# First attention: scores as plain fp32 products over 64 rows, two heads at a time, instead of stacked high and low parts

## The diff under test

`QT` and `KT` get a second buffer for the next pair, and the scores read them directly, each head from its own 64 rows, as plain fp32 products. `Q2`, `KH`, `KL`, the rounding copies and GpSimd's subtractions go. The scores of both heads are issued together at the start of a step, alternating between the banks of `S[0]` and `S[1]`, followed by the two masks; they wait for both exponentials of the step before. On VectorE the copies of the transposed probabilities and the emptying of G now follow the second maximum of a step instead of the first.

```diff
-        QT = sb("QT", [P, N])
-        KT = sb("KT", [P, N])
-        Q2 = sb("Q2", [P, 2, 2, N], F32R)
-        KH = sb("KH", [P, 2, 2, N], F32R)
-        KL = sb("KL", [P, 2, 2, N], F32R)
+        QT = sb("QT", [P, 2, N])
+        KT = sb("KT", [P, 2, N])
...
-            def scores(j, u, i, h):
+            def scores(j, u, i):
                 s = 2 * BT * j + BT * u + i
                 if i == 0:
-                    pe.wait_ge(part_dve if h else part_act, (2 * j + u + 1) * 3)
-                    pe.wait_ge(q_split, (2 * j + u) * 2 + h + 1)
-                    pe.wait_ge(k_split, (2 * j + u) * 4 + 2 * h + 2)
-                if i == GT and h == 0:
+                    pe.wait_ge(g_act, A_FIRST + (2 * j + u) * A_PAIR - A_PAIR + copied(FILLS, "k", "act"))
+                    pe.wait_ge(g_dve, DVE0 + D_FIRST + (2 * j + u) * D_PAIR - D_PAIR + copied(FILLS, "k", "dve"))
+                if i == GT:
                     pe.wait_ge(ot_scaled, 2 * (2 * j + u) + 2)
-                pe.wait_ge(exp_ready, EXP0 + 2 * s - 1 + h)
+                pe.wait_ge(exp_ready, EXP0 + 2 * s)
                 for a, b in blocks_of(i):
-                    for part in (KH, KL):
-                        nc.tensor.matmul(S[h][:, a * P:b * P], Q2[:, u, h, i * P:(i + 1) * P],
-                                         part[:, u, h, a * P:b * P], start=part is KH,
-                                         stop=part is KL and b != i + 1)
-                nc.tensor.matmul(S[h][:, i * P:(i + 1) * P], ident_bf[:, :], causal[:, :],
-                                 start=False, stop=True).then_inc(scores_ready, 1)
+                    for h in range(2):
+                        nc.tensor.matmul(S[h][:, a * P:b * P], QT[OWN[h], u, i * P:(i + 1) * P],
+                                         KT[OWN[h], u, a * P:b * P], start=True, stop=b != i + 1)
+                for h in range(2):
+                    nc.tensor.matmul(S[h][:, i * P:(i + 1) * P], ident_bf[:, :], causal[:, :],
+                                     start=False, stop=True).then_inc(scores_ready, 1)
...
-                        scores(j, u, i, 0)
+                        scores(j, u, i)
...
                         turn(j, u, i, 0)
-                        scores(j, u, i, 1)
                         if i == 2:
                             turn_rinv(2 * j + u, 1)
                         sum_values(j, u, i)
...
-            for n in range(3):
-                part(n, 0, copied(FIRST, "q" if n == 0 else "k", "act"), copied(FIRST, "k", "dve"))
...
-                        if i in PART_ACT:
-                            n = PART_ACT.index(i)
-                            part(n, 1 - u, A_FIRST + (2 * j + u) * A_PAIR + copied(FILLS, "q" if n == 0 else "k", "act"),
-                                 D_FIRST + (2 * j + u) * D_PAIR + copied(FILLS, "k", "dve"))
...
-                            if h == 0:
+                            if h == 1:
                                 copy_runs(j, u, i)
-                            if h == 0 and who == "dve":
+                            if h == 1 and who == "dve":
...
-            split(0, 0)
             with pool.Fori(0, NP // 2) as j:
                 for u in range(2):
                     widen(2 * j + u)
-                    split(1 - u, 2 * j + u + 1)
```

More of the change, by code:

```diff
@@ L274, in attention_a @@
         g_dve = sem("g_dve")
[L275 to L278, removed]
         y_added = sem("y_added")
@@ L290, in attention_a @@
         HI, LO = slice(0, HD), slice(HD, P)
[L291 to L297, removed]
+        OWN = (HI, LO)
         def g_before(fills, n, eng):
@@ L304, in copied @@
             return g_before(fills, max(n + 1 for n in range(len(fills)) if fills[n][0] == kind), who)
-        PART_ACT = [2, 4, 6]
-        PART_DVE = [3, 4, 5]
         def ev_count(i):
@@ L320, in attention_a @@
         EXP0 = 2
+        DVE0 = D_PAIR
         def load_all(block):
@@ L401, in _ @@
             pe.sem_inc(summed, ONE)
+            pe.sem_inc(g_dve, DVE0)
             pe.wait_ge(pair_loaded[0], 32)
@@ L405, in _ @@
                 pe.wait_ge(g_act, g_before(FIRST, n, "act"))
-                pe.wait_ge(g_dve, g_before(FIRST, n, "dve"))
+                pe.wait_ge(g_dve, DVE0 + g_before(FIRST, n, "dve"))
                 pair_fill(kind, half, 0, 0)
@@ L476, in _ @@
                         pe.wait_ge(g_act, A_FIRST + (2 * j + u) * A_PAIR + g_before(FILLS, i, "act"))
-                        pe.wait_ge(g_dve, D_FIRST + (2 * j + u) * D_PAIR + g_before(FILLS, i, "dve"))
+                        pe.wait_ge(g_dve, DVE0 + D_FIRST + (2 * j + u) * D_PAIR + g_before(FILLS, i, "dve"))
                         if kind == "y":
@@ L502, in _ @@
                 pe.wait_ge(g_act, A_FIRST + NP * A_PAIR)
-                pe.wait_ge(g_dve, D_FIRST + NP * D_PAIR + half)
+                pe.wait_ge(g_dve, DVE0 + D_FIRST + NP * D_PAIR + half)
                 pair_fill("y", half, 1, PAIRS - 1)
@@ L508, in _ @@
                     pe.wait_ge(x_added, g - 3)
-                pe.wait_ge(g_dve, D_FIRST + NP * D_PAIR + max(0, g - NG + 3))
+                pe.wait_ge(g_dve, DVE0 + D_FIRST + NP * D_PAIR + max(0, g - NG + 3))
                 for k in range(GT):
@@ L518, in empty_act @@
             if kind in "qk":
-                nc.scalar.activation(dst[:, half * GC:(half + 1) * GC], G[:, :], ACT.Copy,
+                nc.scalar.activation(dst[:, par, half * GC:(half + 1) * GC], G[:, :], ACT.Copy,
                                      scale=SCALE_QK if kind == "q" else 1.0).then_inc(g_act, 1)
@@ L612, in empty_dve @@
                 elif kind == "k":
-                    nc.vector.tensor_copy(KT[:, half * GC:(half + 1) * GC], G[:, :]).then_inc(g_dve, 1)
+                    nc.vector.tensor_copy(KT[:, par, half * GC:(half + 1) * GC], G[:, :]).then_inc(g_dve, 1)
                 else:
@@ L621, in _ @@
                     empty_dve(kind, half, 0, 0, 0)
[L622 to L629, removed]
             dve.wait_ge(bu_loaded, 16)
@@ L667, in _ @@
                                                     op=ALU.max, axis=AX.X, negate=True).then_inc(max_ready, 1)
-                            if h == 0:
+                            if h == 1:
                                 copy_runs(j, u, i)
-                            if h == 0 and who == "dve":
+                            if h == 1 and who == "dve":
                                 dve.wait_ge(proj_ready, len(FIRST) + (2 * j + u) * BT + i + 1)
-                                if kind == "k":
-                                    dve.wait_ge(k_split, (2 * j + u + 1) * 4)
-                                    dve.wait_ge(part_act, (2 * j + u + 1) * 3)
                                 if kind == "y":
-                                    dve.wait_ge(g_dve, D_FIRST + (2 * j + u) * D_PAIR + g_before(FILLS, i, "dve"))
+                                    dve.wait_ge(g_dve, DVE0 + D_FIRST + (2 * j + u) * D_PAIR + g_before(FILLS, i, "dve"))
                                 empty_dve(kind, half, 1 - u, j, u)
@@ L682, in _ @@
                             scale_output(2 * j + u, 1)
[L683 to L686, removed]
             J = NP // 2
@@ L693, in _ @@
                 dve.wait_ge(proj_ready, len(FIRST) + NP * BT + half + 1)
-                dve.wait_ge(g_dve, D_FIRST + NP * D_PAIR + half)
+                dve.wait_ge(g_dve, DVE0 + D_FIRST + NP * D_PAIR + half)
                 ys = YT[:, (B - 1) * N + half * GC:(B - 1) * N + (half + 1) * GC]
@@ L704, in _ @@
         def _(pool):
[L705 to L720, removed]
             def widen(pair):
```

## The program it belongs to

```
q = (x @ w_q).reshape(bs, n, 16, 64) * scale      # x: layernorm of the input; scale = 1/8
k = (x @ w_k).reshape(bs, n, 16, 64) * scale
v = (x @ w_v).reshape(bs, n, 16, 64)
dot = einsum('bqhd,bkhd->bhqk', q, k)
dot = where(causal, dot, -inf)
att = softmax(dot, axis=-1)
out = einsum('bhqk,bkhd->bqhd', att, v).reshape(bs, n, 1024)
return out @ w_u + b_u
```

## Where the time went without the edit

| what | value |
|---|---|
| time, median of 3 runs (lowest, highest) | 1917.84 us (1913.06 to 1918.04) |
| span of the profiled execution | 1916.2 us |
| mean granted TensorE clock over the span | 0.856 |
| TensorE / VectorE / ScalarE / GpSimd busy over the span | 78% / 57% / 46% / 41% |
| TensorE's idle time ahead of the KH products, ended by GpSimd's KL | 11.0 us of the whole span |
| from 600 to 1000 us, mean of one: copy of V's projection, ScalarE, 128x512 | 587 ns |
| from 600 to 1000 us, mean of one: read of an exponential's row sum, ScalarE | 194 ns |

### One profiled run, no edit

One profiled execution on the slowest core, in us unless ns is written; L12 is line 12 of the kernel. 1 busy time (PEld: TensorE's weight loads), 2 busy tenths in 40 slices (PEclk: granted clock), 3 DMA queues, 4 the chain that ended last, 5 costly groups with the idle time before them and its releaser, 6 DMA issues. The chain is left out here.

```text
span 1916.2 us, 38148 instructions
## 1 busy us (share of the span) xinstructions
PE 1487.7 (78%) x11790; PEld 1114.1 (58%) x11790; DVE 1099.6 (57%) x2200; ACT 874.2 (46%) x1922; POOL 791.3 (41%) x596
## 2 busy tenths in 40 slices
PE   4899999999999999999999999957333157473330
PEld 2677777777777777777777777745111035441110
DVE  5557666766765766676676666669322265682213
ACT  3466666666666666666666666613000012220000
POOL 2534533443453443344345344421456420305654
PEclk7899999999999999999999999977555579585555
DMA  7100000000000000000000000021233500303335
GB/s 238 38 17 15 15 30 15 15 30 15 15 23 22 15 15 30 15 15 30 15 15 16 29 15 15 15 57 38 49 67 56 112 16 1 90 20 56 67 55 143
DMA packets 93693, 74.59 MB, mean 39 GB/s; under 512 B 16160, under 2 KB 86144, under 8 KB 93408
## 3 DMA queue, kind: packets, MB, share of 16 engines
q1 hardware_dynamic: 81088, 63.17, 11.0%
q0 software_dynamic: 12576, 11.08, 4.2%
HBM read 36.21 MB, written 21.23 MB: 30 GB/s over the span
## 5 line engine op out<-in xcount | busy, mean ns | idle before, releaser
L579 ACT ACTIVATE probs<-S,negmax 128x640 f32<-128x640 f32 (+7 forms) x512 | 379.5, 741 | 348.0 <-DVE negmax L666 332.6
L666 DVE TENSOR_REDUCE negmax<-S 128x1 f32<-128x640 f32 (+7 forms) x512 | 385.9, 754 | 262.0 <-PE S L425 256.7
L718 POOL TENSOR_TENSOR KL<-KT,KH 64x1024 fp32r<-64x1024 f32 x132 | 323.9, 2454 | 105.8 <-ACT KH L538 90.6
L442 PE MATMUL TP<-ident,probs 128*128 128x128 f32 x2320 | 355.9, 281 | 8.5 <-ACT PT L555 7.9
L442 PEld LDWEIGHTS TP<-ident,probs 128*128 128x128 f32 x2320 | 257.2, 141 | 157.9 <-issue 143.8
L455 PE MATMUL O<-PT,V 128*64 128x128 f32 x4668 | 313.1, 279 | 0.0
L422 PE MATMUL S<-KH,Q 128*128 128x512 f32 (+3 forms) x768 | 302.2, 393 | 11.0 <-POOL KL L718 11.0
L711 POOL TENSOR_TENSOR Q<-QT,Q 64x1024 fp32r<-64x1024 f32 x66 | 156.6, 2372 | 363.3 <-ACT Q L538 339.5
L643 DVE COPY PT<-TP 128x512 f32<-128x512 f32 (+3 forms) x386 | 203.2, 554 | 151.8 <-PE TP L442 148.4
L455 PEld LDWEIGHTS O<-PT,V 128*64 128x64 f32 x4668 | 250.9, 137 | 20.5 <-issue 5.5
L422 PE MATMUL S<-KL,Q 128*128 128x512 f32 (+3 forms) x768 | 256.2, 346 | 0.0
(11 more groups left out here) (154 smaller groups left out, 2003.7 us busy)
## 6 DMA issues: line engine op xcount, KB each, us to landing
xb<-XT SPq DMA_DIRECT2D x32, 512.0 KB, 3.2
zbuf<-zero_tile SPq DMA_DIRECT2D x16, 528.0 KB, 5.6
w_f<-w_in SPq DMA_DIRECT2D x128, 64.0 KB, 2.2
z_f<-zbuf SPq DMA_DIRECT2D x16, 512.0 KB, 7.2
wqk<-wqk_in SPq DMA_DIRECT2D x32, 128.0 KB, 2.0
table<-xn_f SPq DMA_DIRECT2D x8, 512.0 KB, 4.0
wu<-wu_in SPq DMA_DIRECT2D x33, 64.0 KB, 2.7
X<-x_in SPq DMA_DIRECT2D x4, 512.0 KB, 5.7
```

What stands on the lines that cost most here:

```text
L442: last = nc.tensor.transpose(TP[n % 2][:, (k - a) * P:(k - a + 1) * P], probs[:, h, pi % 2, k * P:(k + 1) * P], ident[:, :])
L579: nc.scalar.activation(probs[:, h, i % 2, 0:w], S[h][:, 0:w], ACT.Exp, bias=negmax[:, i % 2, h:h + 1], accum_out=rowsum[:, u, i, h:h + 1]) ...
L666: nc.vector.tensor_reduce(out=negmax[:, i % 2, h:h + 1], in_=S[h][:, 0:(i + 1) * P], op=ALU.max, axis=AX.X, negate=True).then_inc(max_read ...
L718: nc.gpsimd.tensor_tensor(KL[rows, par, h, :], KT[OWN[h], :], KH[OWN[h], par, h, :].bitcast(F32), ALU.subtract).then_inc(k_split, 1)
```

## On the chip

New time over old: 1.0179, so slower.

The changed kernel takes 1951.76 us (median; 1950.9 to 1952.55) against 1917.92 us beside it: 34 us more, a ratio of 1.0179 with a 95% interval of 1.0165 to 1.0193. It is 1.8% slower, clear of the noise, in the direction of the forecast and inside its range, but by 34 us instead of the 117 us of the sum. Counted at a threshold of 2%, as the forecast's three chances are, this is the same time, an outcome that it gave 3%.

A forecast was written before the change was run, and what follows sets the result against it. The prediction took TensorE to bound the first attention. Per pair, 1.5 us more for scores and 2.5 us of exposed chain, 32 x 4.0 - 11 = +117 us, gave 2,035 us, range 1,945 to 2,130.

The forecast's parts named there:

- the forecast's three chances: Outcome for the whole kernel's time: faster 0.17, same 0.03, slower 0.80.
- TensorE bounds the stage: First attention: TensorE is busy nearly without a gap, about 36.5 us per pair of heads, 32 pairs.
- The two heads overlap, but the first and last instruction run alone: 2.4 us for the widest step's products: Widest step's scores: heads' rows overlap in issue order, five times 0.475 is 2.4 us, 2.7 with masks and shape changes.
- The sign that it was taken from: Sums over V, two heads in different array columns, overlap: 1.53 us for 24 instructions against 0.95 for eight.
- 1.5 us a pair more for the score step with masks and changes of shape: Scores on TensorE: widest step 2.7 us against 2.27 before; over the eight steps 1.5 us more per pair.
- 2.5 us a pair of exposed chain: Next scores wait for both exponentials: widest step's 4.4 us chain against 3.83 of other TensorE work; 2.5 us over eight steps.
- 11 us at the start: Start of the first attention: TensorE's 11 us wait for GpSimd goes, subtracted from the loss.
- The other side that the forecast named: Full overlap of the heads, under 10 us per pair instead of some 11.3, chain hidden: about 1,885 us; faster 0.17.

## Looking back

### Why the forecast had the direction right and the size wrong

The main cause of the 34 us is a wait that the joint order of the two heads' scores brings. The order makes each step's scores wait for both exponentials of the step before, and in three steps of eight ScalarE empties a projection between the two. With that copy moved behind the second exponential, and nothing else, the changed kernel took 1924.4 us instead of 1951.8: 27 of the 34 us are this wait. The kernel with the old split operands and only the joint order took 1963.8 us, 46 us more than before, and with the same copy moved it was 12.5 us over the kernel before.

The order cannot be left out, since with the new operands in the old order the kernel took 2238 us: the heads' products overlap only when they are issued together. In the loop the operands are about neutral once the order is given (38.30 us a pair with the split ones, 38.49 with the plain ones), but only as a sum. By two kernels without overlap, 1.6 us a pair goes with the 64-row tiles; the kernel with the split operands pays for rounding copies that stand in the way of others. At the start the new operands save 14 us, since GpSimd has no remainders to make before the first scores.

The forecast had a loss of 4.0 us a pair, on a pair of some 36.5 us; it was 1.57 us, from 36.92 to 38.49. Its terms:

- *TensorE bounds the stage.* Right. TensorE has next to no gap in either kernel (from 400 to 1000 us it sat idle 3.4 us behind other engines before and 10.4 us after), and with 480 us less work on GpSimd, 127 us less on VectorE and 101 us less on ScalarE a pair is no shorter.
- *The two heads overlap, but the first and last instruction run alone: 2.4 us for the widest step's products.* The overlap was right, its form wrong. The widest step's eight instructions took 1.92 us. The sign that it was taken from, V's sums of two heads at 1.53 us, was a duration with a modelled end; up to the next start they took 1.46 us, which says the same. With both heads on the same 64 rows the kernel took 2198.6 us, 247 us more, with 17.07 us of products a pair instead of 9.38, so the overlap is full. The Trainium skill has in "TensorE: Matmul & The Clock Gate", Part 3, that small products in different row groups run concurrently and start some 4 ns apart. The trace agrees: in the widest step the 512-column instructions start in twos, one for each head and less than 0.01 us apart, every 0.43 us.
- *1.5 us a pair more for the score step with masks and changes of shape.* The sum came out at 1.2 us, and that it is so near is luck: products and masks fell by 1.4 us, while the way into the scores cost 1.6 us a pair and the way from the transposes to V's sums another 1.0 us. The forecast had 0.3 us in the widest step for masks and all changes of shape. Before, V's sums followed a mask, and the scores used the same 128 rows as the transposes ahead of them; now V's sums and 64-row scores both follow transposes. With all 128 rows in place of 64, and no overlap in either, the kernel was 52 us faster, so 1.6 us a pair goes with the 64-row tiles; with the overlap it was not measured. "TensorEngine Tiling (Array Packing)", Key Properties, in the Trainium skill says that a change of the tiling mode drains the engine. The trace fits this without proving it: V's sums, which change the column tiles, start 0.13 to 0.15 us later behind transposes than the split scores did, but plain fp32 scores over all rows and columns start 0.11 us later too. So that these 0.13 to 0.15 us are the change of columns is not shown.
- *2.5 us a pair of exposed chain.* This is the step that failed. The wait for both exponentials was there, but it was 0.96 us, which makes 1.54 of the 2.43 us by which the forecast of a pair was off. In the widest step 0.6 us was forecast and 0.16 us was there: the chain was as long as forecast, but TensorE's other work in that step had itself grown from 3.83 to 4.18 us. The 2.5 us for all eight steps was then an estimate without working, four times what the widest step was given. Only the three steps with ScalarE's copy of G between the exponentials wait at all (0.56, 0.24 and 0.16 us). Steps 0 and 1 have such a copy too, but narrow scores and long V sums that hide it, and steps 2, 4 and 5 have none of ScalarE's.
- *Left out of the sum.* TensorE's projections and the output products take 0.67 us a pair less up to the next start (8.05 to 7.38), with the new operands and with the order alone alike. With the new operands in the old order it is 7.38 as well. In the kernel before, the 0.67 us stands in three steps alone (0.37 us in step 5, 0.17 in step 6, 0.13 in step 0), and in step 5 the transposes behind the projection waited for ScalarE's copy of the step before, 0.22 us of it as idle time. So it was wait, which either half of the change takes away; what made it in steps 6 and 0 is not shown.
- *11 us at the start.* It was 14 us. Beside the wait of 10.4 us for GpSimd's remainders, TensorE ran its first step at a granted clock of 0.50 (the 1.2 GHz level) after that wait, and at 1.00 in the changed kernel.

Together: 1.2 + 0.96 - 0.67 is 1.5 us a pair (1.57 counted directly), times 32 is 48 to 50 us, less 14 us is 34 to 36 us, against 34 measured. The other side that the forecast named, full overlap with the chain hidden at 1,885 us, had the overlap right: the products took 9.38 us a pair, 10.35 with their masks, from 11.72 before (it had under 10 from 11.3). Its own numbers, 1.3 us a pair and 11 us at the start, give 1,865 us and not 1,885. With the chain nearly hidden the kernel takes 1924 us; the ways into the scores and V's sums, 2.6 us a pair, stand against what the products and masks save.

What stays open: how the 0.2 us on the way into the scores divides beyond the half that went with 128 rows, and how much of the 0.13 to 0.15 us into V's sums belongs to their columns.

### What to carry to other kernels

When products of two heads are put side by side, each step waits for the slower of two chains: look on the in-order engine that carries both for work that stands between the two links, and move it behind the second. Here one copy of 0.59 us in three steps of eight was worth 27 us. Price a wait step by step, from the engine's other work in that step, and not from the widest step; and look in the new order at what each group of products now follows, also at groups that the change does not touch. Here V's sums started 0.13 to 0.15 us later behind transposes than scores had done, in every step.

### What the runs showed of the hardware

- Two plain fp32 products over different 64 rows of the array, into different banks, ran fully together: 1.06 us for four instructions of 512 columns, against 1.91 us on the same rows.
- A group of products over 64 rows took a fixed 0.2 us beyond its columns before the masks over 128 rows could follow (0.42, 0.63, 0.85 and 1.06 us for widths of 128, 256, 384 and 512, steps of 0.21 us); without overlap, four instructions of 512 columns took 1.91 us over the same 64 rows and 1.72 us over all 128.
- Behind transposes, plain fp32 products over all 128 rows started 0.08 to 0.11 us later than split fp32r products did (behind one transpose 0.166 us, against 0.058 in the old order and 0.085 in the joint one), and over 64 rows 0.09 us later still (0.260 us).
- Plain fp32 over two heads at once cost about what split fp32r products over 128 rows did: 9.4 us a pair against 10.0.
